# Causal attention: one ring of seven PSUM banks in TensorE's order for both kinds of scores and the side work

**Profiler page.** One profiled execution on the slowest core, in us unless ns is written; L12 is line 12 of the kernel. 1 busy time (PEld: TensorE's weight loads), 2 busy tenths in 40 slices (PEclk: granted clock), 3 DMA queues, 4 the chain that ended last, 5 costly groups with the idle time before them and its releaser, 6 DMA issues. The chain is left out here.

```text
span 7081.3 us, 195662 instructions
## 1 busy us (share of the span) xinstructions
PE 6649.9 (94%) x80134; PEld 3787.1 (53%) x80134; DVE 4856.6 (69%) x10360; ACT 3501.3 (49%) x6403; POOL 3197.4 (45%) x1555
## 2 busy tenths in 40 slices
PE   7998999989989999999979999999999999999998
PEld 3444444444444444444346666666666666666665
DVE  5676666666643335556468888888888888888885
ACT  3454445445433333444445555555555555555554
POOL 1101100110110000111168888888888887888885
PEclk9999999999989988999989999999999999999998
DMA  0000000000000000000022222222222222222222
GB/s 35 4 1 1 4 1 1 4 1 1 1 25 0 0 9 1 1 1 1 1 60 47 49 66 51 46 68 50 48 63 54 46 62 56 48 47 71 46 48 58
DMA packets 334510, 208.62 MB, mean 29 GB/s; under 512 B 240520, under 2 KB 268848, under 8 KB 333248
## 3 DMA queue, kind: packets, MB, share of 16 engines
q1 hardware_dynamic: 333632, 196.17, 11.5%
HBM read 39.70 MB, written 2.10 MB: 6 GB/s over the span
## 5 line engine op out<-in xcount | busy, mean ns | idle before, releaser
L1624 POOL TENSOR_TENSOR D_roped<-D_by_cos,D_by_sin 128x1024 f32<-128x1024 f32 x388 | 917.8, 2366 | 541.1 <-DVE D_by_sin L1944 505.3
L1626 POOL TENSOR_TENSOR D_rnorm<-D_norm_c,const_minus_half 128x16 f32<-128x16 f32 x388 | 1130.2, 2913 | 43.9 <-DVE D_norm_c L1955 43.9
L488 DVE TENSOR_REDUCE A_att_part_max<-A_psum 128x1 f32<-128x512 f32 x1024 | 660.8, 686 | 193.8 <-PE A_psum L372 193.3
L1630 POOL TENSOR_TENSOR D_roped<-D_roped,D_rnorm 128x1024 f32<-128x1024 f32 x388 | 738.6, 1904 | 55.9 <-POOL D_rnorm L1626 0.4
L478 POOL TENSOR_TENSOR A_att_inverse_wide<-A_att_inverse,A_att_one 128x512 f32<-128x512 f32 x64 | 66.6, 1040 | 1530.9 <-DVE A_att_inverse L499 1530.9
L381 PEld LDWEIGHTS A_psum<-const_ident,A_att_probs 128*128 128x128 f32 x4096 | 441.9, 142 | 429.1 <-issue 259.2
L1949 DVE TENSOR_REDUCE D_norm<-D_square 128x8 f32<-128x512 f32 x776 | 510.9, 678 | 183.9 <-ACT D_square L1879 176.8
L446 ACT ACTIVATE A_att_probs<-A_psum,A_att_neg_max 128x1024 f32<-128x1024 f32 x512 | 566.1, 1110 | 92.6 <-DVE A_att_neg_max L493 92.6
L381 PE MATMUL A_psum<-const_ident,A_att_probs 128*128 128x128 f32 x4096 | 569.6, 281 | 34.2 <-DVE A_att_probs_t L432 20.2
L449 ACT ACTIVATE A_att_probs_t<-A_psum 128x512 f32<-128x512 f32 x512 | 305.0, 596 | 581.3 <-PE A_psum L381 581.3
L372 PE MATMUL A_psum<-A_k_all,A_q_all 64*128 64x512 f32 x2048 | 528.7, 636 | 47.1 <-ACT A_att_probs L446 41.6
(11 more groups left out here) (260 smaller groups left out, 13250.5 us busy)
## 6 DMA issues: line engine op xcount, KB each, us to landing
D_values<-D_values SPq DMA_DIRECT2D x1544, 64.0 KB, 2.0
D_k_t<-D_k_t SPq DMA_DIRECT2D x386, 64.0 KB
D_x_chunk<-D_xb SPq DMA_DIRECT2D x98, 128.0 KB, 2.6
D_x_tile<-D_xa SPq DMA_DIRECT2D x390, 32.0 KB
D_table<-local_rotary SPq DMA_DIRECT2D x14, 640.0 KB, 7.3
B_w<-gated_w SPq DMA_DIRECT2D x2, 2048.0 KB, 10.3
D_q_w<-local_qkv SPq DMA_DIRECT2D x7, 512.0 KB, 3.5
D_k_w<-local_qkv SPq DMA_DIRECT2D x7, 512.0 KB, 5.3
```

Source lines behind the costliest of these rows:

```text
L488: dve.tensor_reduce(self.part_max[:, h, c:c + 1], self.scores[h][:, c * CH:(c + 1) * CH], AX.X, ALU.max).then_inc(self.part_maxed, 1)
L1624: pool.tensor_tensor(roped[:, which, :], by_cos[:, which, :], by_sin[:, which, :], ALU.add).then_inc(cos_sin_added, 1)
L1626: pool.tensor_tensor(rnorm[:, which, :], norm2_c[:, which, :], consts["minus_half"][:, 0:H], ALU.pow).then_inc(rnorm_made, 1)
L1630: pool.tensor_tensor(heads, heads, rnorm[:, which, :].unsqueeze(2).to_broadcast([P, H, DH]), ALU.mult).then_inc(qk_normed, 1)
```

**Starting point.**

| What | Value |
|---|---|
| median of three runs | 7089.53 us |
| profiled execution, its own time | 7083.17 us |
| its span | 7081.3 us |
| TensorE (PE) busy over the span | 6649.9 us, 94% |
| VectorE (DVE) busy | 4856.6 us, 69% |
| ScalarE (ACT) busy | 3501.3 us, 49% |
| GpSimd (POOL) busy | 3197.4 us, 45% |
| first and last matmul record of the causal attention's scores | 2640.4 and 3521.5 us |

**Task.**

```python
def _L1_attn_ref(x, Wq, Aq, Bq, Wk, Ak, Bk, Wv, Av, Bv, Wp):
    E = 128; H = 16; DH = E // H; LORA_S = 2.0
    def _lora(x, W, A, Bm):
        return x @ W.T + x @ Bm.T @ A.T * LORA_S
    B, T, _ = x.shape                     # 4, 1024
    q = _lora(x, Wq, Aq, Bq).reshape(B, T, H, DH).transpose(0, 2, 1, 3)
    k = _lora(x, Wk, Ak, Bk).reshape(B, T, H, DH).transpose(0, 2, 1, 3)
    v = _lora(x, Wv, Av, Bv).reshape(B, T, H, DH).transpose(0, 2, 1, 3)
    s = jnp.einsum('bhqd,bhkd->bhqk', q, k) / math.sqrt(DH)
    i = jnp.arange(T)[:, None]; j = jnp.arange(T)[None, :]
    s = s + slopes[:, None, None] * (i - j) + jnp.triu(jnp.full((T, T), -jnp.inf), 1)
    p = jax.nn.softmax(s, axis=-1)
    o = jnp.einsum('bhqk,bhkd->bhqd', p, v).transpose(0, 2, 1, 3).reshape(B, T, E)
    return o @ Wp.T

x = _layernorm(x + _L0_attn_ref(x, ...))
x = _layernorm(x + _L0_ffn_ref(x, ...))
x = _layernorm(x + _L1_attn_ref(x, ...))    # the stage of the change
x = _layernorm(x + _L1_ffn_ref(x, ...))
```

**Patch.** Banks 0 to 5 and 7 form one ring of seven. A list of all users (by-query score, by-key score, side work) in the order in which TensorE issues them gives each the bank of its number modulo seven, and each waits until the user seven places before it has been taken. The counter of taken side work is split in two, one for each engine that takes it, and the waits on data that side work produces are named one by one. The unused elementwise result of the diagonal maxima gets eight places in place of three. The order of the work on each engine is as before. The weighted sums stay in bank 6.

```diff
--- before.py
+++ after.py
@@ -1031,6 +1031,32 @@
         return before + sum(j < i for j in CausalPlan.sides(r))
 
     @staticmethod
+    def taker(r, i):
+
+        return "act" if CausalPlan.sides(r)[i] in ("q0", "q1", "v0", "v1") else "dve"
+
+    @staticmethod
+    def sides_taken(engine, r, i):
+
+        return sum(CausalPlan.taker(s, j) == engine for s in CausalPlan.ROUNDS if s <= r
+                   for j in CausalPlan.sides(s) if s < r or j < i)
+
+    @staticmethod
+    def bank_users():
+
+        users = []
+        for r in CausalPlan.ROUNDS:
+            for i in range(CausalPlan.SETS):
+                for h in range(4):
+                    if 0 <= r + 1 < CausalPlan.GROUPS:
+                        users.append(("seen", r + 1, i, h))
+                    if 0 <= r < CausalPlan.GROUPS:
+                        users.append(("keyed", r, i, h))
+                if i in CausalPlan.sides(r):
+                    users.append(("side", r, i, 0))
+        return users
+
+    @staticmethod
     def width(by_key, i):
 
         if by_key:
@@ -1063,23 +1089,29 @@
         queries, keys = sb("queries", [P, 3, S]), sb("keys", [P, 3, S])
         shifted = sb("shifted", [P, 2, S])
         values = sb("values", [P, 2, NT, H, 32])
-        part_max, unused = sb("part_max", [P, 2, 4, 4, 3]), sb("unused", [P, 3, P])
+        part_max, unused = sb("part_max", [P, 2, 4, 4, 3]), sb("unused", [P, 8, P])
         neg_max = sb("neg_max", [P, 2, 4, P])
         probs = sb("probs", [P, PLACES, 4, CH])
         outs, normed = sb("outs", [P, 2, CH]), sb("normed", [P, 4, S])
         inverse, wide_inverse, one = sb("inverse", [P, 2, 4, 4]), sb("wide_inverse", [P, 2, 4, P]), sb("one", [P, 1])
         primer = sb("primer", [P, 1])
         (loaded, updates, updated, cleared, primed, seen, seen_left, part_maxed, max_ready, keyed, exped, cut, weighed,
-         outs_left, side_made, side_left, widened) = (
+         outs_left, side_made, widened) = (
             sem(n) for n in ("loaded", "updates", "updated", "cleared", "primed", "seen", "seen_left", "part_maxed", "max_ready",
-                             "keyed", "exped", "cut", "weighed", "outs_left", "side_made", "side_left",
-                             "widened"))
+                             "keyed", "exped", "cut", "weighed", "outs_left", "side_made", "widened"))
+        side_left = {"act": sem("side_left_act"), "dve": sem("side_left_dve")}
         sources = [(base[n], f"base_{n}") for n in parts] + [(down[n], f"down_{n}") for n in parts] + [(up[n], f"up_{n}") for n in parts]
         sources += [(q_one, "q_one"), (places, "places"), (slopes, "slopes"), (mask, "mask"), (out_w, "out")]
         CLEARED = 7
         rows = lambda h: slice(32 * h, 32 * h + 32)
-        side = bank(7)
         out_bank = bank(6)
+        RING = (0, 1, 2, 3, 4, 5, 7)
+        users = plan.bank_users()
+        nth = {user: n for n, user in enumerate(users)}
+
+        def ring_bank(*user):
+            return bank(RING[nth[user] % len(RING)])
+
         tokens = lambda b, c0, n: x[:, b * ROW + PAD + c0:b * ROW + PAD + c0 + n]
 
         def seen_unit(g, i, h):
@@ -1087,6 +1119,11 @@
 
         def keyed_unit(g, i, n):
             return g * UNITS + 4 * i + n
+
+        def side_taken(r, i):
+
+            engine = plan.taker(r, i)
+            return side_left[engine], plan.sides_taken(engine, r, i) + 1
 
         block = ctx.enter_context(nc.Block())
 
@@ -1102,24 +1139,32 @@
                 pe.matmul(bank(n)[:, 0:wide[part]], down[part][:], up[part][:], start=True, stop=True).then_inc(updates, 1)
             pe.wait_ge(updated, 3)
 
+            def ring_free(*user):
+
+                if nth[user] >= len(RING):
+                    kind, g, i, h = users[nth[user] - len(RING)]
+                    if kind == "seen":
+                        pe.wait_ge(seen_left, seen_unit(g, i, h) + 1)
+                    elif kind == "keyed":
+                        pe.wait_ge(exped, keyed_unit(g, i, h) + 1)
+                    else:
+                        pe.wait_ge(*side_taken(g, i))
+
             def by_query(g, i, h):
 
-                unit = seen_unit(g, i, h)
-                if unit >= 3:
-                    pe.wait_ge(seen_left, unit - 2)
+                ring_free("seen", g, i, h)
                 t, c = plan.BY_QUERY[i]
                 n, _ = plan.width(False, i)
-                pe.matmul(bank(unit % 3)[:, 0:n], queries[rows(h), g % 3, t * P:(t + 1) * P], keys[rows(h), g % 3, c * CH:c * CH + n],
+                pe.matmul(ring_bank("seen", g, i, h)[:, 0:n], queries[rows(h), g % 3, t * P:(t + 1) * P], keys[rows(h), g % 3, c * CH:c * CH + n],
                           start=True, stop=True).then_inc(seen, 1)
 
             def by_key(g, i, n):
 
-                unit, h = keyed_unit(g, i, n), (n + 2) % 4
-                if unit >= 3:
-                    pe.wait_ge(exped, unit - 2)
+                h = (n + 2) % 4
+                ring_free("keyed", g, i, n)
                 c, kt = plan.BY_KEY[i]
                 m, _ = plan.width(True, i)
-                pe.matmul(bank(3 + unit % 3)[:, 0:m], keys[rows(h), g % 3, kt * P:(kt + 1) * P], shifted[rows(h), g % 2, (c + 1) * CH - m:(c + 1) * CH],
+                pe.matmul(ring_bank("keyed", g, i, n)[:, 0:m], keys[rows(h), g % 3, kt * P:(kt + 1) * P], shifted[rows(h), g % 2, (c + 1) * CH - m:(c + 1) * CH],
                           start=True, stop=True).then_inc(keyed, 1)
 
             def weigh(g, i):
@@ -1138,8 +1183,8 @@
 
             def side_work(r, i):
                 work = plan.sides(r)[i]
-                if plan.side_count(r, i):
-                    pe.wait_ge(side_left, plan.side_count(r, i))
+                side = ring_bank("side", r, i, 0)
+                ring_free("side", r, i, 0)
                 if work in ("turn_late", "turn_early"):
                     g, half = (r, 1) if work == "turn_late" else (r + 1, 0)
                     pe.wait_ge(max_ready, 2 * g + half + 1)
@@ -1164,19 +1209,23 @@
                         mm = pe.transpose(side[:, t * P:(t + 1) * P], wide_inverse[:, c, t, :], consts["ident"])
                 else:
                     b, c = (r - 4) // 4, int(work[3])
+                    pe.wait_ge(*side_taken(r, 7))
                     for k in range(4):
                         mm = pe.matmul(side, out_w[:, k, :], normed[:, k, c * CH:(c + 1) * CH], start=(k == 0), stop=(k == 3))
                 mm.then_inc(side_made, 1)
 
             for r in plan.ROUNDS:
                 for i in range(SETS):
-                    if 0 <= r + 1 < G and i in (0, 4):
-
-                        pe.wait_ge(side_left, plan.side_count(r - 1, 5))
+                    if 0 <= r + 1 < G and i == 0:
+
+                        pe.wait_ge(*side_taken(r - 1, 2))
+                        pe.wait_ge(*side_taken(r - 1, 4))
                     if 0 <= r < G and i == 0:
-                        pe.wait_ge(side_left, plan.side_count(r - 1, 5) + 1)
+                        pe.wait_ge(*side_taken(r - 1, 5))
                     if 0 <= r < G and i == 4:
-                        pe.wait_ge(side_left, plan.side_count(r, 0) + 1)
+                        pe.wait_ge(*side_taken(r, 0))
+                        if r % 4 == 0:
+                            pe.wait_ge(*side_taken(r - 1, 9))
                     for h in range(4):
                         if 0 <= r + 1 < G:
                             by_query(r + 1, i, h)
@@ -1203,23 +1252,24 @@
                 act.wait_ge(keyed, unit + 1)
                 if at >= PLACES:
                     act.wait_ge(weighed, at - PLACES + 1)
-                act.activation(probs[:, at % PLACES, h, 0:m], bank(3 + unit % 3)[:, 0:m], ACT.Exp).then_inc(exped, 1)
+                act.activation(probs[:, at % PLACES, h, 0:m], ring_bank("keyed", g, i, n)[:, 0:m], ACT.Exp).then_inc(exped, 1)
 
             def leave_outs(g, c):
                 act.wait_ge(weighed, g * SETS + (SETS if c else 4))
                 if g:
-                    act.wait_ge(side_left, plan.side_count(g - 1 + c, 7 if c else 11) + 1)
+                    act.wait_ge(*side_taken(g - 1 + c, 7 if c else 11))
                 act.activation(outs[:, c, :], out_bank, ACT.Copy).then_inc(outs_left, 1)
 
             def leave_side(r, i):
                 work = plan.sides(r)[i]
                 act.wait_ge(side_made, plan.side_count(r, i) + 1)
+                side = ring_bank("side", r, i, 0)
                 c = int(work[1])
                 if work[0] == "q":
-                    act.activation(queries[:, (r + 2) % 3, c * CH:(c + 1) * CH], side, ACT.Identity, bias=q_one[:], scale=SCALE).then_inc(side_left, 1)
+                    act.activation(queries[:, (r + 2) % 3, c * CH:(c + 1) * CH], side, ACT.Identity, bias=q_one[:], scale=SCALE).then_inc(side_left["act"], 1)
                 else:
                     act.activation(values[:, ((r + 1) // 4) % 2, 4 * c:4 * c + 4, :, 1:9], side.rearrange("p (t h d) -> p t h d", h=H, d=8),
```

(19 more changed lines are left out.)

**Outcome.** The kernel now needs 1.8% less time.

| | kernel before | with the ring of seven |
|---|---|---|
| median | 7090.9 us (7079.9 to 7106.9) | 6956.0 us (6951.1 to 6959.1) |
| ratio | 1 | 0.9816, 95% interval 0.9804 to 0.9828 |
| span of the profiled execution | 7081.3 us | 6954.9 us |
| first matmul of the norm behind the attention | 3541.3 us | 3416.7 us |

The kernel is 135 us faster. In the two traces the spans differ by 126.4 us, and 124.6 of these have been gained when the norm behind the causal attention begins. So all but 2 us of the traced difference has been gained by the end of the stage of the change.

What follows compares the result with a forecast made beforehand. TensorE was taken to bound the causal attention, about 900 of the 7,081 us. About 1.3 us a round times 16 rounds, about 21 us, gave 7,068 us, between 7,040 and 7,094, with chance 0.69 of staying within 0.5%.

Steps and rivals of the forecast that it cites:

- The idle TensorE ahead of the scores: Causal attention: TensorE idle 33.8 us before by-query and 12.2 us before by-key scores; these 46 us are what banks cost.
- the seventh score moves into a hole: Four of twelve sets, by-query scores wider: fourth by-query score takes a bank already free; about 0.2 us, up to 0.6.
- the eighth score waits for a short maximum in place of a 0.6 us exponential: Four of twelve sets: last score waits for a short reduction instead of a 0.6 us exponential; perhaps 0.1 us.
- Where both kinds are equally wide nothing comes of it: Remaining sets: the two last scores run side by side on other rows anyway, so no gain.
- 1.3 us a round times 16 rounds: Causal attention: 0.2 + 0.5 + 0.2 + 0.5 less what lies off TensorE's path, times 16 rounds: about 21 us.
- One order for two takers could hold up scores: By-query scores held up by late ScalarE or side result: 0.3 us in half the sets costs 29 us, near 7,118.

**Why the prediction was wrong.**

The forecast was 7,068 us, 21 less than before; 6956.0 was measured, 135 less. Its mechanism for the full rounds was the right one, but it left out the first and the last round, where almost half of the gain lies, and sized one of its own terms far too low.

**Main cause of the outcome.** Scores were held up by the number of banks that they could fill, in two places, each worth about half of the 124.6 us that the two traces differ by at the end of the stage.

- In the 15 rounds that mix both kinds of scores, a seventh bank instead of a sixth lets the last score but one of each set start without waiting for a score of its own set, and makes the last wait for another engine. A full round went from 49.8 to 45.6 us, 63.9 us in all. With six banks in the common ring it was 49.8 again. With seven banks, but the last score in four sets waiting again for an exponential of its set and the last but one in four others for a maximum of its set, it was 50.2.
- In the first round (by-query scores alone) and the last (by-key scores alone), the one kind had three banks while the three of the other kind stood unused; in the ring it has seven. With the closing work behind the last score (weighing, the output matmul) these two went from 126.3 us (57.7 + 68.6) to 71.3 (27.5 + 43.8). With three scores under way put back in these two rounds alone they took nearly their old lengths: 54.4 us from the first by-query to the first by-key score (55.9 before, 24.2 with seven banks), and 48.5 for the last round without the closing work (48.8 and 24.6).

**Rows for the first step below.** Windows from the first to the last score, before and after. Both hold 5180 matmul records:

```profile
2640.43:3521.60 881.17, 836.00 (x5180) 364.28 (x5180) 494.02 (x1825) 380.94 (x836) 112.16 (x158) 0.94 0.00 1
...
2634.66:3397.70 763.04, 757.16 (x5180) 352.99 (x5180) 486.02 (x1825) 373.90 (x833) 111.50 (x156) 0.99 0.00 1
```

The weight loads of both kinds of scores, before and after (busy us, mean ns of one, then the idle time ahead of them and what ended it):

```profile
L1112 PEld LDWEIGHTS C_psum<-C_keys,C_queries 32*128 32x128 f32 x1536 | 188.8, 193 | 219.7 <-DVE C_part_max L1284 76.9 <-issue 69.3 <-DVE C_part_max L1287 66.1
L1122 PEld LDWEIGHTS C_psum<-C_shifted,C_keys 32*128 32x128 f32 x1536 | 185.5, 189 | 70.3 <-issue 34.9 <-ACT C_probs L1206 31.9
...
L1167 PEld LDWEIGHTS C_psum<-C_shifted,C_keys 32*128 32x128 f32 x1536 | 180.6, 185 | 113.6 <-DVE C_part_max L1334 49.7 <-DVE C_part_max L1337 38.0 <-issue 14.7
L1158 PEld LDWEIGHTS C_psum<-C_keys,C_queries 32*128 32x128 f32 x1536 | 162.1, 185 | 105.9 <-issue 53.1 <-DVE C_part_max L1334 19.8 <-DVE C_part_max L1337 14.8
```

**What the prediction said, step by step.**

- *The idle TensorE ahead of the scores (33.8 us by query, 12.2 by key) is the pool of what banks can give.* Wrong. Four heads' scores run side by side on 32 rows each, and TensorE counts as busy as long as one of them runs, also while the others wait for a bank. Of the 118 us between the two windows above, 39 came out of idle TensorE (45.2 to 5.9 us) and 79 out of time that had counted as busy; a part of these is the clock, 0.94 to 0.99. In 200 us of full rounds, at 1.00 in both, busy time rose by 4% (190.5 to 198.9 us) but instructions by 8% (1258 to 1364). The weight loads stood idle longer than TensorE did until VectorE or ScalarE had read a bank: 174.9 us before (76.9 + 66.1 + 31.9) and 122.3 after (49.7 + 38.0 + 19.8 + 14.8). That is no pool either: it fell by 53 us where 118 were gained. The Trainium skill's Perfetto Trace Analysis, section Identifying the Most-Contended Engine, warns that matmul busy time is a poor measure of TensorE and names the share of weight loads. By that, the trace agrees: 84.07 us of 200 before, 92.10 after, 10% more. The Trainium skill's TensorE: Matmul & The Clock Gate, section The mechanism (of packing small matmuls), describes tiles on different rows as running at once; the trace agrees, with such matmuls starting within 0.01 us of each other.
- *In sets whose by-query scores are the wider, the seventh score moves into a hole: 0.2 us, and up to 0.6 for 512 against 128.* Right. The four sets gave 0.21, 0.64, 0.43 and 0.63 us, 1.91 together, where 1.4 was summed (0.2 + 0.5 + 0.2 + 0.5) and part of it then struck off as lying off the path. Nothing was off the path: all of it came through to the length of the round. With the wait of the seventh score put back in these four sets, a full round gave back 2.2 us.
- *In four other sets the eighth score waits for a short maximum in place of a 0.6 us exponential: perhaps 0.1 us each.* The mechanism was named and its size was off by a factor of five: 0.75, 0.22, 0.71 and 0.53 us, 2.21 a round. The sum that gave 1.3 us a round doesn't show the term at all. The difference of the two instructions alone, 0.6 to 0.28 us in the set with 128 columns by query and 512 by key, was already three times what was written; the narrower matmul ahead of the maximum is also ready sooner, and the eighth score was the last piece of its set and of the wider kind, with nothing beside it. With the wait for the exponential put back in these sets, a round gave back 2.4 us.
- *Where both kinds are equally wide nothing comes of it.* Right: 0 to 0.12 us.
- *1.3 us a round times 16 rounds.* It was 4.2 us times 15 rounds. The sum took all rounds as mixing the two kinds. The one at each end doesn't, and these two gave 55.0 of the 124.6 us: the largest single part of the miss.
- *One order for two takers could hold up scores.* It didn't in any set: no set got longer.

The traces gained 126.4 us, the medians 134.9. The 8.5 us between them are within what single executions of the kernel before scatter (7079.9 to 7106.9).

**What stays open.** In the end rounds the banks and the granted clock moved together: 0.50 and 57.7 us with three by-query banks, 1.00 and 27.5 us with seven. With three scores under way put back, the first round began at 1.00 (2635.8 to 2637 us), was at 0.50 from 2638 to 2640, and had 0.55 over the whole. With six banks it began at 0.50, was at 1.00 from 2648 to 2660 us, and had 0.78 over the whole. So three banks brought the lower clock with them, but the clock is not all of the gain. At equal clock, one set of eight matmul records shows what the banks do alone. The first by-key set of the last round (512 columns) ran at 1.00 in both kernels, in 2.93 us before and 1.14 with seven banks. The 384-column set of the first round took 4.01 us with three banks and 1.66 with six, both at 0.50, and 0.93 with seven at 1.00. How the 55 us split over the whole rounds was not worked out.

The first by-query score came 5.7 us earlier (2634.7 against 2640.4 us). Of these, 4.2 lie between the first side matmul and the first score: 11.5 us before, 7.3 with seven banks, 11.6 with six banks where side work keeps its one bank, 7.6 with side work in the ring and only three scores under way. So these come from side work that no longer waits for its one bank, and in part from the clock (0.50 before, 0.63 with seven). The other 1.6 us lie ahead of anything that the change touches: the first side matmul came between 2620.5 and 2629.8 us in the traces of all these kernels.

**What to carry to other kernels.**

When small matmuls run side by side on parts of the array, don't take idle TensorE for what a bank is worth: go through each kind of set in the timeline and see which release its last scores wait for. The number of instructions in a stretch then tells afterwards what was gained. When buffers are split by kind, look for rounds at the start and the end that have only one kind: a common ring gives them everything. And for a ring, write down for each user of a set whose release it will wait for; the one that ends the set decides, and a single more bank can move it from a long reader to a short one.

**What the runs showed of the hardware.**

In these traces TensorE's busy time does not tell the clock that it was granted. In the kernel before, the round of by-query scores had it busy 49.80 of 56 us (89%), and it was granted 1.2 GHz throughout, up to 2710 us. With six banks in the ring it was busy less and had 2.4 GHz:

```profile
2648.00:2660.00 12.00, 9.16 (x50) 3.94 (x50) 11.40 (x38) 0.69 (x1) 0.00 (x0) 1.00 0.00 0
```

With seven it had 2.4 GHz from the first score to the last of that round, but right behind it, in the first full round, it was busy almost throughout and granted 1.2 GHz for most of 14 us:

```profile
2660.00:2674.00 14.00, 13.85 (x49) 7.82 (x48) 7.09 (x40) 5.93 (x12) 1.28 (x2) 0.51 0.00 1
```

The same kernel in its second trace had 0.72 from 2638 to 2650 us, within the first round, with TensorE busy 11.84 of 12. So the waits for three banks went with a lower clock in both traces that have them, but the lower clock also came without them.

Waits put back beside those of the ring cost slightly more than the same waits had cost by themselves: with both a full round took 50.2 us, where six banks, whose order of release gives the same two waits, took 49.8. Each of the eight sets with a wait put back took 0.06 to 0.07 us longer than with six banks, the two sets of equal widths with no side work between them 0.11 us less. Why was not separated.
